# A graph network layer: the rich nodes' messages summed by TensorE with scaled selections, and the output's norm on GpSimd

**Profiler page.** The page is one execution under the profiler, slowest core; times in us unless marked ns, Lnnn a source line. Parts: engine busy times, 40 slices in busy tenths (PEclk is TensorE's granted clock), DMA queues, the critical chain, the costliest instruction groups (busy, mean ns, idle before and its releaser), DMA issues. The chain is left out here.

```text
span 525.5 us, 19119 instructions
## 1 busy us (share of the span) xinstructions
PE 450.0 (86%) x5191; PEld 373.4 (71%) x5191; DVE 481.1 (92%) x2056; ACT 478.9 (91%) x2050; POOL 259.8 (49%) x319
## 2 busy tenths in 40 slices
PE   0388999999999999999999999999999999998851
PEld 0277887777878777777787777777787777787730
DVE  1659999999999999999999999999999999999981
ACT  0269999999999999999999999999999999999962
POOL 3012355554455564544554655445546555455563
PEclk9999999999999999999999999999999999999995
DMA  4011021122121111222211111222111111211101
GB/s 107 3 52 49 26 52 49 45 62 60 60 60 41 43 56 40 60 60 60 60 50 39 50 40 60 60 60 60 50 40 50 41 59 60 60 51 32 32 22 34
DMA packets 36765, 26.17 MB, mean 50 GB/s; under 512 B 2688, under 2 KB 36736, under 8 KB 36736
## 3 DMA queue, kind: packets, MB, share of 16 engines
q1 hardware_dynamic: 36736, 25.83, 17.1%
HBM read 21.63 MB, written 4.19 MB: 49 GB/s over the span
## 5 line engine op out<-in xcount | busy, mean ns | idle before, releaser
L682 POOL TENSOR_TENSOR rstd<-var,minus_half 128x4 f32<-128x4 f32 (+1 forms) x128 | 149.6, 1169 | 136.1 <-ACT var L601 136.1
L469 PEld LDWEIGHTS pre<-tab,onehot 128*128 128x128 bf16 x2880 | 169.8, 98 | 40.3 <-ACT pre L585 18.0
L469 PE MATMUL pre<-tab,onehot 128*128 128x128 bf16 x2880 | 182.7, 220 | 11.5 <-ACT pre L585 11.5
L871 DVE SCALAR_TENSOR_TENSOR pre<-pre,rstd,g1o 128x128 f32<-128x128 f32 x480 | 135.3, 348 | 2.2 <-issue 2.1
L597 ACT ACTIVATE squares<-pre 128x128 bf16<-128x128 f32 x480 | 128.6, 301 | 1.0 <-PE pre L469 0.9
L597 ACT ACTIVATION_READ_ACCUMULATOR squares<-pre 128x1 f32 x480 | 111.7, 233 | 0.0
L895 DVE SCALAR_TENSOR_TENSOR agg<-msg,wgt,agg 128x128 f32<-128x128 f32 x320 | 91.4, 342 | 0.0
L607 ACT ACTIVATE msg<-pre 128x512 f32<-128x512 f32 (+1 forms) x128 | 73.9, 578 | 0.2 <-PE pre L477 0.2
L458 PE MATMUL pre<-own,sel 128*128 128x384 f32 x128 | 49.0, 506 | 15.9 <-DVE onehot L855 12.6
L585 ACT COPY pre<-own 128x512 f32<-128x512 f32 x96 | 59.6, 621 | 0.4
L699 POOL TENSOR_TENSOR y<-upd,g2o 128x256 f32<-128x256 f32 x32 | 23.5, 735 | 70.0 <-issue 32.0
(11 more groups left out here) (167 smaller groups left out, 1053.1 us busy)
## 6 DMA issues: line engine op xcount, KB each, us to landing
adj_sb<-in_adj SPq DMA_DIRECT2D x32, 256.0 KB, 2.7
xt_sb<-in_xt SPq DMA_DIRECT2D x32, 128.0 KB, 2.4
xt_late<-in_xt SPq DMA_DIRECT2D x32, 128.0 KB, 2.1
x_sb<-in_x SPq DMA_DIRECT2D x32, 128.0 KB, 2.3
out<-y_out SPq DMA_DIRECT2D x32, 128.0 KB, 1.8
w<-in_L_gnn_W SPq DMA_DIRECT2D x2, 128.0 KB, 2.3
bias<-in_L_gnn_b SPq DMA_DIRECT2D x2, 64.0 KB, 3.7
bias<-in_L_gnn_be SPq DMA_DIRECT2D x1, 64.0 KB, 4.3
```

The lines of the kernel that those rows point to most:

```text
L469: last = pe.matmul(pre[T.bank][:, q, :], pick, tab[:, G.par, part, jb, 0:O], start=False, stop=(jb == NH - 1 and part == 2), skip_group_ch ...
L682: pool.tensor_tensor(rstd[:, T.buf, 0:kn], var1[:, T.buf, 0:kn], minus_half[:, 0:kn], ALU.pow).then_inc(rstd_done, 1)
L871: ins = dve.scalar_tensor_tensor(pre[T.bank][:, q, :], pre[T.bank][:, q, :], rstd[:, T.buf, q:q + 1], g1o[:, :], ALU.mult, ALU.mult)
```

**Timings so far.**

| | before |
|---|---|
| time, median of 3 (us) | 529.77 (528.24 to 530.37) |
| profiled execution (us) | 527.56 |
| its span (us) | 525.5 |
| VectorE (DVE) busy | 481.1 us, 92% |
| ScalarE (ACT) busy | 478.9 us, 91% |
| TensorE (PE) busy | 450.0 us, 86% |
| GpSimd (POOL) busy | 259.8 us, 49% |

**Reference program.**

```python
m_j = jnp.einsum('bnd,do->bno', node_features, W1[:D])
m_i = jnp.einsum('bnd,do->bno', node_features, W1[D:])
pre = m_j[:, None, :, :] + m_i[:, :, None, :] + b1
msg = jax.nn.gelu(_layernorm(pre, g1, be1), approximate=False)
agg = jnp.einsum('bijo,bij->bio', msg, adjacency)
upd_in = jnp.concatenate([node_features, agg], axis=-1)
updated = _layernorm(upd_in @ W2 + b2, g2, be2)
...
x = _layernorm(x + updated)   # the last norm: no gain, no bias
```

**Patch.** TensorE sums the rich messages: sel_t becomes three matrices, one per slot, which ScalarE writes from the transposed selection, each scaled by that slot's weights, and three products with the messages themselves replace the one with agg_r. VectorE's three instructions on agg_r are gone; KTOT, its number of sums per graph, is 12 where it was 15. The output's norm, (y - mean) * rstd, moves from ScalarE (with a shift that VectorE made) to GpSimd, which takes mean and rstd directly; it is placed in GpSimd's order behind VectorE's sums of a step. The order of some instructions changes with it: sel_t is made one graph later, in step 3; `copy_agg_t` and `copy_sel` on ScalarE and `number_rich`, `select_rich`, `keep_weights` and some one-hots on VectorE are moved.

```diff
-    KTOT = (S - 1) * BASE_TILES + RICH_SLOTS
+    KTOT = (S - 1) * BASE_TILES
...
-        sel_t = sb("sel_t", [P, 2, NH, P])
+        sel_t = sb("sel_t", [P, RICH_SLOTS, NH, P])
...
             if fast:
                 nc.tensor.wait_ge(selt_done, G.n)
-                nc.tensor.matmul(end_ps[:, 0, :, :], agg_r[:, :], sel_t[:, G.par], start=True, stop=False, skip_group_check=True)
+                nc.tensor.wait_ge(gelu_done, S * G.n)
+                for q in range(RICH_SLOTS):
+                    nc.tensor.matmul(end_ps[:, 0, :, :], msg[:, S - 1, q, :], sel_t[:, q], start=(q == 0), stop=False, skip_group_check=True)
...
         def copy_sel_t(G):
             act = nc.scalar
             act.wait_ge(selt_psd, G.n)
-            wait(act, aggt_ps, G.n - 2)
-            act.copy(sel_t[:, G.par], sel_ps[:, :, :]).then_inc(selt_done, 1)
+            act.wait_ge(wgtr_done, G.n)
+            wait(act, aggt_ps, G.n - 1)
+            for q in range(RICH_SLOTS):
+                last = act.activation(sel_t[:, q], sel_ps[:, :, :], ACT.Identity, scale=wgt_r[:, G.par, q:q + 1])
+            last.then_inc(selt_done, 1)
...
-        def out_norm(G):
-            act = nc.scalar
-            act.wait_ge(shift3_done, G.n)
-            wait(act, out_written[G.par], 16 * (G.m - 1))
-            for h in range(NH):
-                last = act.activation(y_out[:, G.par, h, :], y[:, G.par, h, :], ACT.Identity, bias=shift3[:, h:h + 1], scale=rstd3[:, h:h + 1])
-            last.then_inc(y_done, 1)
...
+        def out_norm(G, at=0):
+
+            pool = nc.gpsimd
+            wait(pool, acc_done, at)
+            pool.wait_ge(rstd3_done, G.n)
+            wait(pool, out_written[G.par], 16 * (G.m - 1))
+            pool.tensor_tensor(pool_carrier[:, :], minus_half[:, 0:1], minus_half[:, 0:1], ALU.mult)
+            for h in range(NH):
+                last = pool.tensor_scalar(y_out[:, G.par, h, :], y[:, G.par, h, :], moments3[:, G.par, h, 0:1], rstd3[:, h:h + 1],
+                                          ALU.subtract, ALU.mult)
+            last.then_inc(y_done, 1)
...
-            if is_rich:
-                first, back, a, w = q == 0, 1, agg_r[:, :], wgt_r[:, G.par, q:q + 1]
-            else:
-                k, h = T.levels[q // NH], q % NH
-                first, back, a, w = k == 0, NH, agg[:, G.par, h, :], wgt[:, G.par, h, k:k + 1]
+            k, h = T.levels[q // NH], q % NH
+            first, a, w = k == 0, agg[:, G.par, h, :], wgt[:, G.par, h, k:k + 1]
...
-        def out_shift(G):
-            dve = nc.vector
-            dve.wait_ge(rstd3_done, G.n)
-            wait(dve, y_done, G.n - 1)
-            dve.scalar_tensor_tensor(shift3[:, :], moments3[:, :, 0], -1.0, rstd3[:, :], ALU.mult, ALU.mult).then_inc(shift3_done, 1)
...
-                if i == 2 and there(g, c):
-                    transpose_sel(graph(g, c), 2 * g + c + 2 if there(g, c + 1) else B)
+                if i == 2 and there(g, c - 1):
+                    transpose_sel(graph(g, c - 1), 2 * g + c + 2 if there(g, c + 1) else B)
...
-                if i == 1 and there(g, c - 4):
-                    out_norm(graph(g, c - 4))
-                if i == 3 and there(g, c + 1):
-                    copy_sel(graph(g, c + 1))
+                if i == 1 and there(g, c - 2):
+                    copy_agg_t(graph(g, c - 2))
+                if i == 3 and there(g, c - 1):
+                    copy_sel_t(graph(g, c - 1))
...
+                if i == 1 and there(g, c - 4):
+                    out_norm(graph(g, c - 4), accs_before(g, c, i + 1))
...
-        AHEAD = ((2,), (), (1, 2), (2,))
+        AHEAD = ((2,), (), (1,), (1, 2))
...
-                if there(g, c, i - 4):
+                if i != 3 and there(g, c, i - 4):
```

More of the change, by code:

```diff
@@ L170, in gnn_kernel @@
         wgt_r = sb("wgt_r", [P, 2, RICH_SLOTS])
-        agg_r = sb("agg_r", [P, O])
         onehot = sb("onehot", [P, NBUF, 4, NH, P], bf16)
@@ L188, in gnn_kernel @@
         stats3 = sb("stats3", [P, NH, 6])
-        moments3 = sb("moments3", [P, NH, 2])
+        moments3 = sb("moments3", [P, 2, NH, 2])
         veps3 = sb("veps3", [P, NH])
         rstd3 = sb("rstd3", [P, NH])
-        shift3 = sb("shift3", [P, NH])
         y = sb("y", [P, 2, NH, O])
@@ L195, in gnn_kernel @@
         carrier = sb("carrier", [P, 6])
+        pool_carrier = sb("pool_carrier", [P, 1])
         over_by = sb("over_by", [P, COUNTS])
@@ L295, in gnn_kernel @@
         rstd3_done = sem("rstd3_done")
-        shift3_done = sem("shift3_done")
         y_done = sem("y_done")
@@ L380, in degrees @@
             nc.tensor.wait_ge(maskt_sb, G.n)
-            wait(nc.tensor, selt_done, G.n - 2)
+            wait(nc.tensor, selt_done, G.n - 3)
             for h in range(NH):
@@ L601, in square, with gelu @@
             nc.scalar.activation(var1[:, T.buf, 0:kn], ssq[:, T.buf, 0:kn], ACT.Identity, bias=eps_o[:, 0:1]).then_inc(var_done, 1)
-        def gelu(T, acc_free):
+        def gelu(T, read, free):
             nc.scalar.wait_ge(shift_done, T.s + 1)
-            wait(nc.scalar, acc_done, acc_free)
+            wait(nc.scalar, read, free)
             kn = T.kn
@@ L649, in out_var @@
             wait(nc.scalar, rstd3_done, G.n - 1)
-            nc.scalar.activation(veps3[:, :], moments3[:, :, 1], ACT.Identity, bias=eps[:, 0:1]).then_inc(veps3_done, 1)
-        def out_norm(G):
-            act = nc.scalar
-            act.wait_ge(shift3_done, G.n)
-            wait(act, out_written[G.par], 16 * (G.m - 1))
-            for h in range(NH):
-                last = act.activation(y_out[:, G.par, h, :], y[:, G.par, h, :], ACT.Identity, bias=shift3[:, h:h + 1], scale=rstd3[:, h:h + 1])
-            last.then_inc(y_done, 1)
+            nc.scalar.activation(veps3[:, :], moments3[:, G.par, :, 1], ACT.Identity, bias=eps[:, 0:1]).then_inc(veps3_done, 1)
         def update_norm(G):
@@ L827, in select_rich @@
             wait(dve, pre_done, s_free)
+            wait(dve, selt_psd, G.n - 2)
             for a, parts in enumerate((slice(0, RICH), slice(RICH, P))):
@@ L832, in select_rich, with rich_weights @@
             last.then_inc(sel_done, 1)
-        def rich_weights(G, a_free):
+        def rich_weights(G):
             dve = nc.vector
@@ L838, in rich_weights @@
             dve.wait_ge(rankr_done, G.n)
-            wait(dve, acc_done, a_free)
+            wait(dve, selt_done, G.n - 2)
             for q in range(RICH_SLOTS):
@@ L877, in acc_slot @@
             dve = nc.vector
-            is_rich = T.levels is None
             if q == 0:
                 dve.wait_ge(gelu_done, T.s + 1)
-                if is_rich:
-                    dve.wait_ge(wgtr_done, G.n)
-                else:
-                    dve.wait_ge(wgt_done, G.n)
-            if is_rich:
-                first, back, a, w = q == 0, 1, agg_r[:, :], wgt_r[:, G.par, q:q + 1]
-            else:
-                k, h = T.levels[q // NH], q % NH
-                first, back, a, w = k == 0, NH, agg[:, G.par, h, :], wgt[:, G.par, h, k:k + 1]
+                dve.wait_ge(wgt_done, G.n)
+            k, h = T.levels[q // NH], q % NH
+            first, a, w = k == 0, agg[:, G.par, h, :], wgt[:, G.par, h, k:k + 1]
             if first:
@@ L893, in acc_slot @@
             else:
-                dve.wait_ge(acc_done, T.a + q - back + 1)
+                dve.wait_ge(acc_done, T.a + q - NH + 1)
                 ins = dve.scalar_tensor_tensor(a, msg[:, T.buf, q, :], w, a, ALU.mult, ALU.add)
@@ L907, in gen_acc, with out_moments @@
             dve.scalar_tensor_tensor(a, msg[:, T.buf, q, :], wgt[:, G.par, T.h, k:k + 1], a, ALU.mult, ALU.add).then_inc(acc_done, 1)
-        def out_moments(G):
+        def out_moments(G, back):
             dve = nc.vector
@@ L916, in out_moments @@
             wait(dve, veps3_done, G.n - 1)
+            wait(dve, y_done, G.n - back)
             dve.memset(carrier[:, 4:5], 0.0)
             for h in range(NH):
-                last = dve.bn_aggr(moments3[:, h, :], stats3[:, h, :])
+                last = dve.bn_aggr(moments3[:, G.par, h, :], stats3[:, h, :])
             last.then_inc(mom3_done, 1)
-        def out_shift(G):
-            dve = nc.vector
-            dve.wait_ge(rstd3_done, G.n)
-            wait(dve, y_done, G.n - 1)
-            dve.scalar_tensor_tensor(shift3[:, :], moments3[:, :, 0], -1.0, rstd3[:, :], ALU.mult, ALU.mult).then_inc(shift3_done, 1)
         def graph(g, c):
@@ L988, in act_graph @@
                 if there(g, c, i - 3):
-                    T = step(g, c, i - 3)[1]
-                    gelu(T, T.a - KTOT + T.kn)
+                    G, T = step(g, c, i - 3)
+                    if T.levels is None:
+                        gelu(T, aggt_ps, G.n - 1)
+                    else:
+                        gelu(T, acc_done, T.a - KTOT + T.kn)
                 if i == 0 and there(g, c + 1):
                     copy_rank(graph(g, c + 1), S * (2 * g + c - 1) + S - 1)
-                if i == 1 and there(g, c - 4):
```

(39 more changed lines are left out.)

**Estimate beforehand.** VectorE and ScalarE were taken as full, with ScalarE's work per graph setting the time: 0 to 5 us more over 32 graphs, with a little for TensorE about +2 us, giving 531.5 us, 8 times in 10 between 524 and 539.

**Outcome.** Slower: a run takes 4.4% more time than it did.

| | before | after |
|---|---|---|
| time, median (us) | 529.07 (4 runs, 528.24 to 530.37) | 552.13 (4 runs, 551.68 to 553.84) |
| profiled execution's span (us) | 525.5 | 550.1 |
| VectorE busy | 481.1 us, 92% | 452.5 us, 82% |
| ScalarE busy | 478.9 us, 91% | 488.0 us, 89% |
| TensorE busy | 450.0 us, 86% | 460.1 us, 84% |

The kernel became slower: the ratio is 1.044, 95% interval 1.0405 to 1.0474, 23 us more.

What follows compares the result with a forecast made beforehand.

Steps and rivals of the forecast that it cites:

- two full engines: In the kernel's middle, VectorE is busy 15.25 us and ScalarE 15.33 us of each 15.5 us.
- VectorE's relief is off the path: VectorE loses agg_r's multiply-adds and the shift, leaving about 1 us slack per graph; alone this buys nothing.
- ScalarE's exchange: Per graph ScalarE swaps the 0.26 us copy and 0.76 us norm for three scaled passes, 1.02 to 1.17 us.
- TensorE becomes a third full engine, a little for it: about +2 us in all: Two more fp32 products, 1.2 us per graph, just fill TensorE's 1.17 us idle; a little added, about +2 us total.
- GpSimd can take the norm: GpSimd, busy 8.27 us of each 15.5 us in the middle, has room for the output's norm.

**Why the prediction was wrong.**

The prediction was 531.5 us, with 524 to 539 us as the range and 0.37 for slower by over 0.5%. The time is 552.13 us, 4.4% slower. It went by two full engines, and held that VectorE's relief buys nothing, that ScalarE's exchange of work costs 0 to 0.15 us per graph, and that TensorE's added work just fits into its idle time.

**The main cause.** TensorE got two more fp32 products of 256 columns per graph, 0.87 us in the profile (1.46 us for six passes where two took 0.59 us), and they stand in its order shortly before the bias product, TensorE's last addition to the PSUM bank that ScalarE's gelu of step 2 reads. ScalarE, the engine that sets the time, then waits: 0.43 us per graph ahead of that gelu and 0.16 us behind late gathers, 0.59 of the 0.62 us by which a graph grew (14.97 to 15.59 us). With two of the three products left out the changed kernel took 534.95 us; with the two put into TensorE's idle time ahead of its count of degrees, so that it did as much as ever, 535.04 us; with two more products added to the kernel before and nothing else, 542.1 us. So the products alone cost 13 us, and leaving them out of the changed kernel gives back 17 of its 23 us.

**"VectorE's relief is off the path": right.** VectorE had 14.71 us of work in 14.97 us and now has 13.96 us in 15.59 us. That the time rose with it says little, since the products hide it; but with two of the products left out, and VectorE as relieved, a graph still took 15.05 us, no less than the 14.97 us before.

**ScalarE's exchange, forecast at 0 to 0.15 us more per graph: right.** Three scaled passes occupy 1.07 us, 0.36 us each, where 0.34 to 0.39 us was estimated; less the 0.26 us of the copy and the 0.76 us of the norm, the net is 0.05 us. A pass with its scale in memory holds ScalarE 0.10 us longer than the plain copy (0.36 against 0.26 us). The Trainium skill (ScalarE: Activation LUTs, "What ACT_TABLE_LOAD costs") gives about 93 ns for each per-partition pointer operand. This trace agrees, though the plain copy is also another kind of instruction, and no run separates the two.

**"TensorE becomes a third full engine, a little for it: about +2 us in all": the step that failed.** It compared TensorE's added time (1.2 us: twice the 0.59 us that the profile shows for one product, the tail of which overlaps the next instruction; 0.87 us was measured) with its mean idle time (1.17 us in 15.5 us) and found that it just fits. That the term was too large did not save it: idle time is of use only where it stands in the order. The trace of before held the answer:

```profile
252.13 0.27 PE L366 MATMUL tab_ps<-bias_rows,ones 128*128 128x256 bf16 x1 [0.29 <-ACT code L628]
...
255.12 0.38 PE L477 MATMUL pre<-bias_rows,ones 128*128 128x512 bf16 x1
...
255.78 0.40 ACT L634 COPY agg_t<-turn_ps 128x256 f32<-128x256 f32 x1
256.05 0.64 ACT L607 ACTIVATE msg<-pre 128x512 f32<-128x512 f32 x1
```

The bias product of that gelu ended at 255.50 us and the gelu began at 256.05 us, 0.55 us later. The transposed sum, begun at 254.67 and 0.61 us long, ended 0.50 us before ScalarE's copy of it at 255.78 us. So TensorE had some 0.5 us to spare in this stretch, which begins where it waits for ScalarE's code copy, and the added work was 0.87 us. The overdraft, 0.3 to 0.4 us on each of 32 graphs, is an estimate of 10 to 12 us, and adding the products alone to the kernel before did cost 13 us. The changed kernel lost more by them, 17 us; there TensorE enters the stretch late, held by sel_t (below), and no run isolates that difference. The sum of busy times misled twice: after the change TensorE is less busy (14.07 of 15.59 us), and with the products moved it is more busy (14.46 of 15.06 us) and the kernel faster by 17 us. The Trainium skill (Perfetto Trace Analysis, "Identifying the Most-Contended Engine") warns that TensorE's matmul busy share is no good measure of how close a kernel is to its roofline, because pipelined matmuls look shorter in a trace. These two runs agree in so far as nearly the same number of matmuls per graph (168 and 170) shows as 14.07 and 14.46 us busy; that the place in the order decides is this case's own finding.

**The late sel_t, which the prediction did not weigh, is a small part.** The change has ScalarE write sel_t at the start of step 3, just when TensorE wants to begin its count of degrees there. TensorE waits 1.52 us for it, its longest wait of the middle. With sel_t made earlier, in step 2, the way from ScalarE's code copy to the gelu shrank from 5.20 to 5.00 us only, because behind that wait stands the next one, the table's product for the code copy. The 0.20 us was lost again at once, since ScalarE's seed (its copy of own rows into a PSUM bank) now stood right behind the gelu whose bank it overwrites (0.66 us instead of 0.47 us), and the kernel took 552.6 us. When the copy of sel was put between them as well, it left the stretch where ScalarE waited anyway, and the kernel took 557.2 us. Both repairs brought a cost of their own, so what the late sel_t costs by itself, some 0.2 us per graph at the gelu, was read from the trace and not measured as a time.

**GpSimd can take the norm: right.** It was said that GpSimd has room. VectorE's waits for GpSimd's powers are among the larger idle times after (23.6 us over the span), and they suggested that the norm delays the powers. With the norm cut down to one column of each half, 0.73 us per graph instead of 1.57 us, the kernel took 550.8 us, ratio 1.0428 (1.0404 to 1.0453), against 552.1 us, ratio 1.0440 (1.0405 to 1.0474). The waits stayed (23.1 us), so the norm does not make them: after it GpSimd is idle 0.65 us, until ScalarE has what the next power reads.

**What stays open.** With two of the three products left out the kernel is still 6 us slower than the kernel before. The two profiled executions differ by 7.7 us: 3.5 us lie in the 27 graphs between the fifth and the last adjacency load (406.5 against 403.0 us) and 3.8 us behind the last one (65.1 against 61.3 us). ScalarE's 0.05 us per graph would be 1.4 us of the 3.5, by an estimate. The norm on GpSimd may account for about 1.4 us of the end (67.3 us with it, 65.9 us with one column, one execution each, in a kernel whose executions differ by up to 4 us); the rest, perhaps the selection that is now made a graph later, was not isolated. Nor was the norm on GpSimd alone on the kernel before tried.

**What to carry to other kernels.**

Before work is moved to an engine with idle time, find where in its fixed order the new instruction will stand and read two times from the trace: when the result that the limiting engine takes next was ready, and when it was taken. That difference is all the room there is, however idle the engine is on average; the same amount of matmul work cost 17 us in one place and nothing measurable in another. An engine that waits for another has free room in the waited-for stretch: the copy of sel, 0.29 us long, cost nothing there, and moved out of it the kernel went from 552.6 to 557.2 us, though it filled 0.19 us of another wait in its new place.

**What the runs showed of the hardware that was not expected.**

- A ScalarE pass over 128 x 256 from PSUM takes 0.36 us with a scale read from memory (1.07 us for three) and 0.26 us as a plain copy, so splitting one copy into three scaled ones costs four times the copy, not three.
- The output's norm of 128 x 128 took 0.80 us on GpSimd (two in 1.57 us), where ScalarE had needed 0.38 us of its time for each. On one column it still took GpSimd 0.38 us: 128 times fewer elements, but only half the time.
- Waits that the profile shows as idle time are a lower bound: 0.30 us was shown ahead of the gelu where the start came 0.43 us late, and a seed that waited 0.19 us for the gelu just before it on its own engine showed none, because the records of neighbouring instructions overlap.
